# An audio tower on eight cores: TensorE without its fill products

**Profiler page.** The page is one execution under the profiler, slowest core; times in us unless marked ns, Lnnn a source line. Parts: engine busy times, 40 slices in busy tenths (PEclk is TensorE's granted clock), DMA queues, the critical chain, the costliest instruction groups (busy, mean ns, idle before and its releaser), DMA issues.

```text
span 306.4 us, 6838 instructions; the slowest of 8 cores (305.2 to 306.4 us)
## 1 busy us (share of the span) xinstructions
PE 286.0 (93%) x2519; PEld 256.7 (84%) x2520; DVE 257.7 (84%) x593; ACT 219.2 (72%) x447; POOL 188.5 (62%) x233
## 2 busy tenths in 40 slices
PE   6889998998999999999998999999999999899990
PEld 2678567788998988998998899899899998699990
DVE  2757978599999999999899999999999853678885
ACT  2558676857897796886877878688787877937440
POOL 6681002979466787567677756767475544257895
PEclk9999595599999999999999999999999999999996
DMA  7832000000000000000000000000000000000003
GB/s 144 279 78 61 1 2 0 2 1 0 2 0 2 0 4 2 0 2 0 2 0 3 0 3 0 3 2 0 3 0 2 3 0 0 2 3 0 2 7 59
DMA packets 6517, 5.19 MB, mean 17 GB/s; under 512 B 4589, under 2 KB 5973, under 8 KB 6485
## 3 DMA queue, kind: packets, MB, share of 16 engines
q1 hardware_dynamic: 5753, 4.19, 5.5%
q10 hardware_dynamic: 732, 0.58, 1.0%
HBM read 3.24 MB, written 0.51 MB: 12 GB/s over the span
## 4 chain that ended last, share of the span: by engine, by line
PE 61%; DVE 17%; issue 8%; POOL 8%; ACT 3%; DMA 3%; DVEq 0%; SPq 0%; POOLq 0%
PE ps L1066 26%; PE ps L988 7%; PE ps L1081 6%; POOL Fl L1574 5%; DVE fx L1771 4%; DVE Fh L1780 4%; PE ps L1096 4%; PE ps L1149 3%; DVE nmax L1867 2%; PE ps L1019 2%; DMA chan<-in_chan 2%; PE ps L1013 2%; PE ps L1188 1%; PE ps L985 1%; PE ps L1044 1%
## 5 line engine op out<-in xcount | busy, mean ns | idle before, releaser
L1574 POOL TENSOR_TENSOR Fl<-fx,Fh 128x496 fp32r<-128x496 f32 x81 | 103.2, 1280 | 66.8 <-DVE Fh L1780 59.5
L1066 PE MATMUL ps<-fkh,Fh 128*124 128x248 f32 x384 | 72.2, 297 | 0.6 <-ACT Fh L1428 0.3
L1771 DVE SCALAR_TENSOR_TENSOR fx<-fg,mix,ps 128x496 f32<-128x496 f32 x96 | 68.9, 720 | 2.0 <-ACT ps L1288 1.9
L1066 PE MATMUL ps<-fkh,Fl 128*124 128x248 f32 x384 | 66.7, 283 | 3.0 <-POOL Fl L1574 3.0
L1288 ACT ACTIVATE ps<-fq,mix 128x496 f32<-128x496 f32 x96 | 65.3, 683 | 1.3 <-DVE fx L1771 1.1
L1066 PE MATMUL ps<-fkl,Fh 128*124 128x248 f32 x384 | 65.6, 280 | 0.0
L1352 ACT ACTIVATE prob<-ps,nmax 124x248 f32<-124x248 f32 x128 | 52.6, 464 | 14.5 <-DVE nmax L1867 14.3
L1066 PEld LDWEIGHTS ps<-fkh,Fl 128*124 128x124 f32 x384 | 53.9, 188 | 4.6 <-POOL Fl L1574 4.5
L1066 PEld LDWEIGHTS ps<-fkh,Fh 128*124 128x124 f32 x384 | 54.6, 189 | 3.6 <-issue 1.4
L1780 DVE CAST Fh<-fx 128x496 fp32r<-128x496 f32 x90 | 55.1, 612 | 0.0
L1066 PEld LDWEIGHTS ps<-fkl,Fh 128*124 128x124 f32 x384 | 53.9, 188 | 0.0
(11 more groups left out here) (266 smaller groups left out, 497.5 us busy)
## 6 DMA issues: line engine op xcount, KB each, us to landing
xt<-in_x SPq DMA_DIRECT2D x3, 224.0 KB, 6.3
late<-in_late SPq DMA_DIRECT2D x1, 644.0 KB, 10.2
oT<-in_wall SPq DMA_DIRECT2D x1, 520.0 KB, 11.1
zs<-zh SPq DMA_DIRECT2D x8, 62.0 KB, 2.1
zs<-zl SPq DMA_DIRECT2D x8, 62.0 KB, 2.2
out_dram<-h_all SPq DMA_DIRECT2D x4, 112.0 KB
wf<-in_wf SPq DMA_DIRECT2D x1, 416.0 KB, 8.9
weights<-in_weights SPq DMA_DIRECT2D x1, 256.0 KB, 7.2
```

The lines of the kernel that those rows point to most:

```text
L1066: mm = pe.matmul(dst, F_[:, u % 2, o, ft, b * N + t * NT:b * N + (t + 1) * NT], k_[:, par, ft, b * N:(b + 1) * N], start=n == 0, stop=n == ...
L1574: gp.tensor_tensor(Fl[:, u % 2, o, ft, :], fx[:, k % 4], Fh[:, u % 2, o, ft, :].bitcast(F32), ALU.subtract).then_inc(lo_ready[True], 1)
L1771: nv.scalar_tensor_tensor(out=fx[:, k % 4], in0=fg[:, (par + shift) % 2, ft, :], scalar=mix[:, 1, ft, head:head + 1], in1=part(n), op0=ALU ...
```

**Old kernel.**

| what | us |
|---|---|
| median of 3 runs | 308.15 (308.12 to 309.21) |
| profiled execution, its own time | 308.24 |
| its span on the slowest core | 306.4 (cores 305.2 to 306.4) |
| TensorE busy in the span | 286.0 (93%) |
| TensorE's weight loads | 256.7 (84%) |
| VectorE busy | 257.7 (84%) |
| ScalarE busy | 219.2 (72%) |
| GpSimd busy | 188.5 (62%) |
| TensorE's share of the chain that ended last | 61% |

**Reference program.**

```python
h = conv(sign(x), sign(kernel)) + bias            # (64, 248, 64)
h = (h - moving_mean) * rsqrt(moving_var + 1e-3) + beta
q, k, v = heads(layernorm(h) @ w_qkv.T + b_qkv)
dots = einsum('bhnd,bhmd->bhnm', q, k)
grass = einsum('bhnd,bhmd->bhnm', qr(q).Q, qr(k).Q) ** 2 * grassman_scale
a = concat([dots * scale, dots ** 2 * riem_scale, grass], 1)   # 24 maps
a = softmax(einsum('oc,bcnm->bonm', conv_w, batchnorm(a)) + conv_b)
h = h + merge(einsum('bhnm,bhmd->bhnd', a, v)) @ w_proj.T + b_proj
H = gelu(layernorm(h) @ W1 + b1)
p = softmax(H @ Wg + bg); e = argmax(p)
h = h + p[e] * (H @ Wd[e] + bd[e])
```

**Patch.** All calls of `keep_busy` and what they needed (the tile `busy`, its fill with ones on VectorE and its semaphore, the bank's name) are taken out; so are the two waits for `mixed_ready` that stood between the last fills. The fills of the front were 128x512 in bf16, those behind M and in the mixing stage 128x496 in fp32r. Everything that is read is computed as before, in the same order.

```diff
-            busy, busy_ready = sb("busy", [128, 128 + 512], BF16, stack=st), sem("busy_ready")
...
-                def keep_busy(n, p):
-                    for _ in range(n):
-                        pe.matmul(ps[:, Y_BANK + p, :], busy[:, 0:128], busy[:, 128:], start=True, stop=True)
...
-                pe.wait_ge(busy_ready, 1)
-                keep_busy(16, 3)
                 pe.wait_ge(ident_ready, 1)
                 turn_x(0)
-                keep_busy(4, 3)
                 conv(0)
                 turn_x(1)
-                keep_busy(3, 3)
                 turn_x(2)
                 conv(1)
                 turn_x(3)
                 conv(2)
                 turn_z(0)
                 conv(3)
-                keep_busy(2, 0)
                 turn_z(1)
...
-                nv.memset(busy[:], 1.0).then_inc(busy_ready, 1)
...
-                    def keep_busy(n, bank):
-                        for _ in range(n):
-                            pe.matmul(ps[:, bank, 0:PW], whi[:, 0:128], zs[:, 0], start=True, stop=True)
...
                         m_products(M_BANK, 2 * H, ident[0:BH, 0:2 * H], wide_ready)
-                        keep_busy(2, FILL_BANK)
                         product(T_G1)
                         product(T_G2)
                         product(T_G3)
                         pe.wait_ge(rest_free, RESTS_TAKEN[-1])
                         m_products(COMPACT_BANK, B, bmask[0:BH, 0:B], m_ready)
-                        pe.wait_ge(mixed_ready, 1)
-                        keep_busy(1, FILL_BANK)
-                        pe.wait_ge(mixed_ready, 2)
-                        keep_busy(1, FILL_BANK)
```

More of the change, by code:

```diff
@@ L826, in audio_tower @@
             REST_BANKS = (2, 1, 6)
-            FILL_BANK = 0
             WALL_THIRDS = ((0, 348), (348, 696), (696, 2 * (E + E * C)))
```

**Forecast.** The prediction took TensorE's clock in the front, whose chain feeds the later stages, to set the cost: 308.15 - 0.2 + 1.5 + 1.5 + 0.5 = 311.5 us, in a range of 308.4 to 316.5 us.

**After the run.** New time over old: 1.0081, so slower.

The kernel without the fills takes 311.85 us (median of 4 runs, 311.0 to 312.61) against 308.68 us (308.12 to 309.54) for the kernel before in the same comparison; the ratio is 1.0081, with a 95% interval of 1.0042 to 1.0120. By that ratio it is slower by about 2.5 us; the two medians lie 3.2 us apart. The profiled execution took 311.65 us; its slowest core, core 4, has a span of 309.8 us, the eight cores lie between 307.5 and 309.8 us.

The account below looks back on a forecast made before the run.

Parts of the forecast that it names:

- removing the fills gains at most 0.2 us: Fills stand in TensorE's waits; at most 0.87 us on the path, nearly all a staying ScalarE wait; 0.2 us gain.
- about 1.5 us are lost up to some 16 us: Transposes, convolutions and first projections: some 2.5 us of TensorE work at half clock, part otherwise bound, puts 1.5 us on path.
- about 1.5 us more are lost in the projections, until the clock rises near 21 us: Dense projections: the clock is expected to rise during them, near 21 us, after losing about 1.5 us more.
- the first set of small products behind the factored Gram matrices (M) might run slow, for 0.5 us: First set of M: even chances that it now runs at the lower clock, counted as 0.5 us.
- the delay of the front goes to the end undiminished: Stages behind the front are fed by its chain, so a delay of the front goes to the end.
- by 46 us the two fills behind M had not kept the clock up: Behind M: by 46 us the clock is at 0.50 in spite of the two fills there.
- a front at the lower clock: Without fills, transposes, convolutions and first projections meet the lower TensorE clock; slower by over 0.5% was given 0.70.
- the 308.15 us from which the sum starts: Starting time in the forecast's sum, to which the gain and the losses were applied to reach 311.5 us.

**Why the prediction was right in its outcome, and where its terms were off.**

Forecast was 311.5 us, in a range of 308.4 to 316.5 us, slower with a chance of 0.70; measured were 311.85 us.

The main cause: the fills' columns kept TensorE's clock at 2.4 GHz during the transposes, convolutions and first projections. Without them this stretch ran at 1.2 GHz, and the time from the first transposes to the first Q product (the first product that needs the stacked copy of z) rose from 11.88 to 14.50 us, as medians of the eight cores; behind it, medians of the stages differ by 0.12 us or less. That accounts for the 2.5 us (0.81%) that the kernel lost. With only the front's 25 fills removed, the kernel was slower by 0.75%; with only the four late ones removed, the ratio was 0.9995 (0.9965 to 1.0025); with all front fills in place but 8 columns wide, and the late ones out, it was slower by 0.89%. So it is the columns that count, not the instructions.

The Trainium skill, "TensorE: Matmul & The Clock Gate", section "Part 1: The HAM clock gate", puts it so: "the default state is throttled, and activity releases the throttle." The trace agrees: the first 256-column projections ran 0.213 us apart, and the same shapes 0.12 us apart where fills had gone before. The same page of the Trainium skill, in its section "Wait — 56ns, not 53.3ns?", has cold products start exactly their columns over 1.2 GHz apart, an estimate of 0.213 us for 256 columns by that page, which is the measured spacing.

Point by point:

- That removing the fills gains at most 0.2 us: the size was right, but the loss hides it. With only the load's fills kept, the clock stayed up on two cores, and there the way from the first transposes to the first projections took 7.55 us, against 7.71 us with the nine fills between the convolutions: these cost 0.16 us. In the changed kernel ScalarE's copy takes the fills' place in the chain, and the first convolution starts 1.50 us behind the transposes instead of 1.30 us. The last two fills had lain in a wait for Fh, an operand of the first scores; it now shows as 1.44 us of idle time in place of 0.33 us.
- That about 1.5 us are lost up to some 16 us: under-sized. From the first transposes to the first projections it is (1.50 + 8.63) - (1.30 + 6.41) = 2.4 us. The prediction counted 2.5 us of TensorE's work there and took part of it as bound by other things than the clock. But the four sets of twelve convolution products alone had taken 3.33 us (0.84, 0.82, 0.85 and 0.82 us), and they follow one another in the chain; without the fills they took 5.75 us (1.46 us and three times 1.43 us), a factor of 1.7.
- That about 1.5 us more are lost in the projections, until the clock rises near 21 us: the clock did come back between 20.3 and 22.0 us on the slowest core. But this step failed on the path. The projections lost 1.0 us in the medians (3.30 against 2.29 us). Behind them TensorE waits for the stacked copy of z to land; that wait was in the trace of before, 1.01 us ahead of the first Q product. The stretch that holds it, from the Gram matrices to the first Q product, shrank from 1.88 to 0.84 us, which takes up the whole loss in the medians. On the slowest core of each execution it takes up less: the projections lost 1.4 us (3.68 against 2.29 us), the stretch behind them gave back 0.35 us (1.34 against 1.69 us), and some 1.0 us was left. The prediction counted a busy stretch as path without looking for the wait behind it.
- That the first set of small products behind the factored Gram matrices (M) might run slow, for 0.5 us: it did not, on any core of the kernel after; on the slowest it took 1.57 us against 1.64 us. The median stretch from the gather to the first G product, which holds this set, is 19.10 us against 19.19 us.
- That the delay of the front goes to the end undiminished: so it was; from the first scores to the end the cores take 252.79 us against 252.91 us.
- That by 46 us the two fills behind M had not kept the clock up, so that nothing depends on them: for the time this holds, as the run without the late fills shows. It does not hold for each core: with the late fills kept and the front's gone, three of eight cores ran the second set of 48 small products in 1.57 us instead of 2.73 us, at the higher clock, and the kernel was still slower by 0.75%.

So the mechanism was as forecast, a front at the lower clock; the sizes and, for the projections, the path were not. The terms 1.5 + 1.5 + 0.5 - 0.2 = 3.3 us were summed. Measured, as means over the cores (which add up as medians do not), are 2.3 us up to the projections, with the small gain in it, 0.2 us for the projections and the wait behind them together, and nothing for M: 2.5 us. That 311.5 us came so near to 311.85 us is in part luck: one term was too small and the others too large, and the kernel before took 308.68 us in the comparison, 0.5 us more than the 308.15 us from which the sum starts.

What stays open: on the slowest core of the profiled execution the stretch from the gather to the first G product took 20.34 us, 1.1 us more than on the slowest core before. Over the kernels measured, cores take 18.6 to 20.6 us there; with the front's fills kept and the late ones removed, two cores took 20.42 and 20.49 us. It goes with the clock: on that core of the kernel after the granted clock stood at 0.50 or little above from 32 to 42 us; on a core of the same execution that took 18.61 us it was at 0.50 from 34 to 36 us and back at 1.00 by 38 us. Why it stays low longer on one core than on another is not shown. Nor is it shown that the change makes this more frequent. Cores with a mean granted clock of at most 0.95, whose spans are some 2 us longer than those of the others, are 9 of 32 in the four runs of the kernel after and 32 of 280 in 35 runs of the kernel before; but they are also 17 of 80 with only the late fills removed, where the time did not change. The cores above 0.95 have a median span of 307.9 us in the kernel after and of 305.5 to 305.8 us in the kernel before, so most of the loss, 2.1 to 2.4 us, does not depend on it.

**What to carry to other kernels.**

A product that nobody reads can pay for itself where TensorE works in short pieces between other engines' steps: here 25 of them held off 0.8%, and the nine between the convolutions cost 0.16 us where the clock held without them. Both parts were needed: one to raise the clock ahead of the first real product, one to hold it across the gaps; either set alone left the kernel 0.5% slower. Before counting a slower clock as lost time, look for the wait that ends the stretch: where a transfer was due behind it here, the projections' loss of 1.0 us cost the median core nothing, and the slowest core 1.0 of its 1.4 us. And fills whose removal moves nothing, like the four late ones here, can go.

**What the runs showed of the hardware.**

- At the head of these profiles the granted clock reads 1.00 whether TensorE runs at it or not. In the kernel after it reads 1.00 from 12 to 20 us, where 256-column products are 0.213 us apart, that is 1.2 GHz; where 0.50 was recorded (only the load's fills kept, 15 to 20 us), the spacing is the same. At the head of a program, go by the spacing of products of a known width.
- The cores of one execution differ. With only the load's fills kept, the clock held through the convolutions and projections on core 1 (11.56 us from the first transposes to the first Q product) and fell on core 2 (13.65 us), with the same program.
- The clock also fell while TensorE's busy time was full. On core 4 of the kernel after it was busy 2.00 of 2.00 us in each of these stretches, and the granted clock went to 0.50 and stayed there:

```profile
30.00:32.00 2.00, 2.00 (x49) 1.98 (x48) 1.79 (x8) 1.97 (x4) 0.50 (x1) 0.91 0.03 8
32.00:34.00 2.00, 2.00 (x17) 1.49 (x15) 1.75 (x11) 1.02 (x3) 0.00 (x0) 0.50 0.00 0
38.00:40.00 2.00, 2.00 (x5) 1.00 (x3) 1.79 (x13) 1.40 (x3) 0.00 (x0) 0.50 0.00 0
```
